# A gated cross-attention block on one core: the order of the first two batches' preparation, of the FFN weight and of the last batch's statistics

**Trace summary.** How to read it: one execution, slowest core, us unless ns; L and a number is a source line. 1 busy time by engine, 2 the same in 40 slices (tenths; PEclk the granted TensorE clock), 3 DMA queues, 4 the chain that set the end, 5 groups by cost and what they waited for, 6 DMA issues and landing times.

```text
span 302.4 us, 9683 instructions
## 1 busy us (share of the span) xinstructions
PE 273.1 (90%) x3269; PEld 194.9 (64%) x3269; DVE 229.3 (76%) x796; ACT 181.2 (60%) x452; POOL 175.3 (58%) x424
## 2 busy tenths in 40 slices
PE   8459769999999999999999999999999999998841
PEld 7236446766767676767777776777676767766520
DVE  1624947686888888898979797889787988986443
ACT  1344256654767676767676766767676767666510
POOL 3344655452768676676757575757675857544220
PEclk9956999999999999999999999999999999999975
DMA  7965794973463546455455445545546334400101
GB/s 217 126 126 157 193 230 126 264 188 87 105 183 105 156 125 172 118 127 153 111 166 132 131 126 142 141 122 147 144 113 173 104 106 106 134 1 3 34 0 33
DMA packets 37969, 38.74 MB, mean 128 GB/s; under 512 B 17712, under 2 KB 35488, under 8 KB 37920
## 3 DMA queue, kind: packets, MB, share of 16 engines
q1 hardware_dynamic: 37920, 38.12, 48.8%
HBM read 11.57 MB, written 1.84 MB: 44 GB/s over the span
## 4 chain that ended last, share of the span: by engine, by line
PE 61%; DVE 9%; DMA 8%; issue 8%; POOL 5%; ACT 5%; SPq 4%; POOLq 0%; ACTq 0%; DVEq 0%
PE job_ps L358 21%; PE o_ps L358 11%; PE st_ps L358 11%; PE rows_ps L358 10%; DMA q_stack<-m_t 4%; DVE masked_scores L718 4%; DMA bo_row<-bo_in 4%; PE job_ps L371 4%; SPq L279 2%; ACT p_t L564 2%; PE job_ps L399 2%; ACT k_part L579 2%; PE job_ps L420 1%; DVE q_low L826 1%; PE job_ps L406 1%
## 5 line engine op out<-in xcount | busy, mean ns | idle before, releaser
L718 DVE CUSTOM_DVE_ANT_0 masked_scores<-rows_ps,penalty 112x375 bf16<-112x375 f32 x256 | 131.3, 544 | 32.0 <-PE rows_ps L358 31.4
L564 ACT ACTIVATE p_t<-st_ps 128x448 f32<-128x448 f32 (+1 forms) x192 | 103.6, 542 | 40.0 <-PE st_ps L358 39.5
L358 PE MATMUL rows_ps<-k_stack,q_stack 96*112 96x375 bf16 x256 | 76.3, 338 | 1.7 <-DVE row_max L718 1.3
L358 PEld LDWEIGHTS st_ps<-q_stack,k_stack 99*128 99x128 bf16 x768 | 55.5, 99 | 28.7 <-ACT p_t L564 6.7
L358 PE MATMUL st_ps<-q_stack,k_stack 99*128 99x112 bf16 x768 | 69.4, 212 | 3.8 <-DMA q_stack<-m_t 1.8
L358 PE MATMUL job_ps<-ctx_sb,wq_sb 128*128 128x375 f32 x128 | 50.9, 523 | 0.2 <-DVE scale_row L884 0.2
L358 PE MATMUL o_ps<-p_t,v_ones 128*17 128x112 f32 (+1 forms) x1536 | 50.2, 261 | 0.1
L358 PEld LDWEIGHTS rows_ps<-k_stack,q_stack 96*112 96x112 bf16 x256 | 29.0, 128 | 20.1 <-issue 8.6
L358 PEld LDWEIGHTS o_ps<-p_t,v_ones 128*17 128x17 f32 (+1 forms) x1536 | 33.4, 97 | 11.7 <-issue 6.6
L960 POOL TENSOR_TENSOR k_part<-k_rest,k_part 128x375 bf16<-128x375 f32 x32 | 28.6, 894 | 20.5 <-DVE k_part L727 16.6
L572 ACT ACTIVATE k<-job_ps,bq_sb 128x375 f32<-128x375 f32 x32 | 18.4, 575 | 32.6 <-PE job_ps L358 32.5
(11 more groups left out here) (98 smaller groups left out, 388.2 us busy)
## 6 DMA issues: line engine op xcount, KB each, us to landing
k_stack<-k_part SPq DMA_DIRECT2D x96, 192.0 KB, 3.0
ctx_sb<-ctx_t_in SPq DMA_DIRECT2D x16, 375.0 KB, 3.5
q_stack<-q_part SPq DMA_DIRECT2D x96, 56.0 KB, 2.4
mask_sb<-mask_in SPq DMA_DIRECT2D x4, 656.2 KB, 7.4
x_sb<-x_in SPq DMA_DIRECT2D x8, 224.0 KB, 3.6
out_dram<-final SPq DMA_DIRECT2D x7, 224.0 KB, 2.8
q_stack<-m_t SPq DMA_DIRECT2D x32, 5.2 KB
wq_sb<-wq_t_in SPq DMA_DIRECT2D x1, 256.0 KB, 2.6
```

The lines of the kernel that those rows point to most:

```text
L358: return nc.tensor.matmul(out_, lhs_t, rhs, start=start, stop=stop, skip_group_check=True)
L564: nc.scalar.activation(p_t[0:CHUNK[c], n % NP_, :], st_ps[n % NT][0:CHUNK[c], 0:G * S], ACT.Exp).then_inc(s_p, 1)
L718: nc.vector.tensor_tensor_reduce(out=masked_scores[:, r % NR, :], in0=rows_ps[r % NR][0:S, 0:KEYS], in1=penalty[:, b, 0:KEYS], scale=1.0, ...
```

**Starting point.**

| what | before |
|---|---|
| time, median of 3 runs (lowest to highest) | 302.62 us (302.0 to 302.72) |
| the profiled execution: its own time, its span | 304.17 us, 302.4 us |
| TensorE busy | 273.1 us (90%) |
| VectorE / ScalarE / GpSimd busy | 229.3 / 181.2 / 175.3 us |
| granted TensorE clock, 0 to 10, 15 to 25, 30 to 290 us | 1.00, 0.50, 1.00 |
| first row scores of batch 0 on TensorE | 28.21 us |
| transposed scores of batch 0 after the wait for its row maxima | 39.65 us |
| to landing, loads of the start (issue to landing) | bo_row 11.2 us, ones rows of the key stack 9.7 us, masks 7.9 us, x 3.9 us |

**Reference program.**

```python
def attention(q, k, v, mask, Wq, bq, Wo, bo):
    qh, kh, vh = (split_heads(z @ Wq.T + bq) for z in (q, k, v))
    scores = einsum('bhqd,bhkd->bhqk', qh, kh) / sqrt(DK)
    p = softmax(where(mask == 0, -1e9, scores))
    return merge_heads(p @ vh) @ Wo.T + bo

def ffn(lhs, rhs):                 # int8, scales by row of lhs and column of rhs
    ls, rs = absmax(lhs, 2) / 127, absmax(rhs, 0) / 127
    return (round(lhs / ls) @ round(rhs / rs)) * ls * rs

x = x + tanh(g_xattn) * attention(layernorm(x), ctx, ctx, mask, Wq, bq, Wo, bo)
x = x + tanh(g_ffn) * ffn(layernorm(x), ffn_rhs)
```

**Change tried.** Batch 0's query chain (statistics, normalise, transpose, projection, copy, parts, stores) is put ahead of its key chain, and x is the first load. Batches 0 and 1 are prepared in straight-line sequences of their own on ScalarE, VectorE and GpSimd instead of by the unit tables; the gate, which needs `bo_row`, moves behind both batches' key copies. The masks come in groups of 1, 3, 4, 4 and 4 batches instead of four of 4. The FFN weight is loaded in period 0 and quantised in three pieces in period 1, its transposes and scale row are jobs of period 2. In period 16 VectorE computes the last batch's residual, spread, centring and scale at unit 4, ahead of the FFN scaling of batch 14; `to_int` takes one operation less in its chain. TensorE's warm-up has 8 products instead of 10.

```diff
+    GROUPS = ((0, 1), (1, MB)) + tuple((b, b + MB) for b in range(MB, NB, MB))
...
-        FIRST_JOBS = {4: [("k0", 3)], 5: [("k1", 3)], 6: [("xt", 3)], 10: [("qp", 3)]}
-        ONCE_JOBS = {(0, 0): [("f0", 0)], (0, 8): [("f1", 0)], (1, 3): [("f2", 0)],
-                     (1, 6): [("f3", 0)], (-2, 0): [("rt", 0)], (-2, 7): [("sc", 0)]}
+        FIRST_JOBS = {4: [("xt", 3)], 5: [("qp", 3)], 6: [("k0", 3)], 10: [("k1", 3)]}
+        SECOND_JOBS = {1: [("k0", 3)], 2: [("k1", 3)], 3: [("xt", 3)], 4: [("qp", 3)],
+                       6: [("v0", 2)], 7: [("v1", 2)], 8: [("v2", 2)]}
+        ONCE_JOBS = {(0, 0): [("f0", 0)], (0, 8): [("f1", 0)], (1, 1): [("f2", 0)], (1, 6): [("f3", 0)],
+                     (2, 0): [("rt", 0)], (2, 4): [("sc", 0)]}
         PERIODS = range(-3, NB + 2)
         START = PERIODS[0]
 
         LAST_JOBS = {3: [("ot", -1)], 4: [("nt", -1)], 5: [("wo", -1)], 7: [("q8", -2)], 8: [("ff", -2)]}
 
         def jobs_at(t, u):
-            table = FIRST_JOBS if t == START else LAST_JOBS if t == NB else JOBS
+            table = {START: FIRST_JOBS, START + 1: SECOND_JOBS, NB: LAST_JOBS}.get(t, JOBS)
             return [(k, t + lag) for k, lag in table.get(u, []) if 0 <= t + lag < NB] + ONCE_JOBS.get((t, u), [])
 
-        PENALTY_UNITS = ((-2, 8), (0, 5), (0, 11), (1, 3))
-        MASK_LOADS = {(-1): (1,), 0: (2, 3)}
-        MIN_UNITS = ((0, 1), (0, 9), (1, 4), (1, 7))
-        WEIGHT_UNIT, ROWS_UNIT, SCALE_UNIT = (-3, 7), (-2, 1), (-2, 7)
+        PENALTY_UNITS = {(-1, 9): 1, (0, 5): 2, (0, 11): 3, (1, 2): 4}
+        MASK_LOADS = {-2: (1,), -1: (2,), 0: (3, 4)}
+        MIN_UNITS = ((0, 1), (0, 9), (1, 1), (1, 7))
+        WEIGHT_UNITS, ROWS_UNIT, SCALE_UNIT = ((1, 0), (1, 4), (1, 8)), (2, 0), (2, 4)
         FIRST_BRANCHED = 2
-        WARM_UP = 10
+        WARM_UP = 8
...
+            load_x(0)
             sp.dma_start(wq_sb[:], wq_t).then_inc(s_wq, 16)
             load_ctx(0)
             sp.dma_start(bq_sb[:], bq).then_inc(s_wq, 16)
-            load_x(0)
-            sp.dma_start(rhs_sb[:], rhs_t).then_inc(s_rhs_w, 16)
             load_ctx(1)
             load_masks(0)
             sp.dma_start(gates[:, 0:1], g_xattn.partition_broadcast(S)).then_inc(s_gates, 16)
             sp.dma_start(gates[:, 1:2], g_ffn.partition_broadcast(S)).then_inc(s_gates, 16)
             sp.dma_start(bo_row[:], bo.partition_broadcast(S)).then_inc(s_gates, 16)
+            for part in (HI, MID, LO):
+                fill_q(0, part)
+            for part in (HI, MID, LO):
+                fill_k(0, part)
             sp.wait_ge(s_const, 3)
             for i in range(TERMS, STACK):
                 sp.dma_start(k_stack[i:i + 1, :, :, :, :].rearrange("p j h a n -> p (j h a n)"),
                              ones_bf[:, :]).then_inc(s_ones, 16)
             for t in PERIODS:
-                if has(t + 2):
+                if has(t + 2) and t + 2 >= 1:
                     fill_k(t + 2, HI)
                     fill_q(t + 2, HI)
                 if has(t):
                     max_rows(t, 1)
-                if has(t + 2):
+                if has(t + 2) and t + 2 >= 1:
                     fill_k(t + 2, MID)
                     fill_q(t + 2, MID)
                     fill_k(t + 2, LO)
                     fill_q(t + 2, LO)
+                if t < 0 and has(t + 1):
+                    max_rows(t + 1, 0)
+                for i in MASK_LOADS.get(t, ()):
+                    load_masks(i)
                 if 2 <= t + 4 < NB:
                     load_ctx(t + 4)
                 if t % 2 == 0 and 1 <= (t + 4) // 2 < NB // 2:
                     load_x((t + 4) // 2)
-                if has(t + 1):
-                    max_rows(t + 1, 0)
-                for i in MASK_LOADS.get(t, ()):
-                    load_masks(i)
                 if t == 0:
                     sp.dma_start(wo_sb[:], wo_t).then_inc(s_wo, 16)
+                    sp.dma_start(rhs_sb[:], rhs_t).then_inc(s_rhs_w, 16)
+                if t >= 0 and has(t + 1):
+                    max_rows(t + 1, 0)
                 b = t - 2
...
-            for t in PERIODS:
+            y_copy(0)
+            q_copy(0)
+            k_copy(0, 0)
+            k_high(0, 0)
+            k_copy(0, 1)
+            k_high(0, 1)
+            k_copy(1, 0)
+            k_high(1, 0)
+            k_copy(1, 1)
+            k_high(1, 1)
+            y_copy(1)
+            gate()
+            q_copy(1)
+            for c in range(KC):
+                v_copy(0, c)
+            for t in PERIODS[2:]:
                 for u in range(UNITS):
                     n = UNITS * t + u
                     if 0 <= n < UNITS * NB:
                         exp(n)
-                    if t == START:
-                        if u == 4:
-                            k_copy(t + 3, 0)
-                            k_high(t + 3, 0)
-                        if u == 5:
-                            k_copy(t + 3, 1)
-                            k_high(t + 3, 1)
-                        if u == 6:
-                            y_copy(t + 3)
-                            gate()
+                    if t < 0 and u == 0:
                         continue
...
-                settle(nc.vector.reciprocal(inv_scale[:, :], row_scale[:, b % 2:b % 2 + 1]))
-                nc.vector.tensor_tensor(to_int[:, :], inv_scale[:, :], rstd2[:, :], ALU.mult).then_inc(s_toint, 1)
+                nc.vector.tensor_scalar(row_scale[:, b % 2:b % 2 + 1], amax_n[:, :], 1.0 / INT8_MAX, None, ALU.mult)
+                settle(nc.vector.reciprocal(inv_scale[:, :], amax_n[:, :]))
+                nc.vector.tensor_scalar(to_int[:, :], inv_scale[:, :], rstd2[:, 0:1], INT8_MAX,
+                                        ALU.mult, ALU.mult).then_inc(s_toint, 1)
...
+            x_statistics(0)
+            normalise(0)
+            q_mid(0)
+            k_mid(0, 0)
+            k_mid(0, 1)
+            x_statistics(1)
+            make_penalties(0)
+            normalise(1)
+            k_mid(1, 0)
+            k_mid(1, 1)
+            for t in PERIODS[2:]:
                 for u in range(UNITS):
                     heads = list(heads_in(u)) if has(t + 1) else []
-                    if u == (4 if t < NB else 1) and has(t - 1):
+                    if u == 4 and has(t - 1) and t < NB:
                         divide_by_sum(t - 1)
-                    if u == (10 if t < NB else 4) and has(t - 1):
+                    if u == 10 and has(t - 1) and t < NB:
                         gated_residual(t - 1)
                     for h in heads:
                         max_of_row(t + 1, h)
                     if u == 1 and has(t + 3):
                         x_statistics(t + 3)
+                    if u == 1 and t == NB:
+                        divide_by_sum(t - 1)
                     if u == 2 and has(t - 2):
                         round_rows(t - 2)
-                    if u == 3 and has(t + 2):
+                    if u == 3 and has(t + 2) and t + 2 >= 2:
                         k_mid(t + 2, 1)
                     if u == 4 and has(t + 2):
                         q_mid(t + 2)
+                    if u == 4 and t == NB:
+                        gated_residual(t - 1)
+                        spread_of_x1(t - 1)
+                        centre(t - 1)
+                        quant_scale_last()
                     if u == 6 and has(t + 3):
                         normalise(t + 3)
                     if u == 7 and has(t - 2):
@@ -913,20 +952,22 @@
                             add_up_last()
                     if u == 10 and has(t + 3):
                         k_mid(t + 3, 0)
-                    if u == 10 and has(t - 1):
+                    if u == 10 and has(t - 1) and t < NB:
                         spread_of_x1(t - 1)
-                    if u == 11 and has(t - 1):
+                    if u == 11 and has(t - 1) and t < NB:
                         centre(t - 1)
-                    if u == 11 and t - 1 == NB - 1:
-                        quant_scale_last()
                     if (t, u) in PENALTY_UNITS:
-                        make_penalties(PENALTY_UNITS.index((t, u)))
+                        make_penalties(PENALTY_UNITS[(t, u)])
                     if (t, u) in MIN_UNITS:
                         lowest_penalty(MIN_UNITS.index((t, u)))
                     if (t, u) == MIN_UNITS[-1]:
                         mask_flag()
-                    if (t, u) == WEIGHT_UNIT:
-                        ffn_weight()
+                    if (t, u) == WEIGHT_UNITS[0]:
+                        ffn_weight_scale()
+                    if (t, u) == WEIGHT_UNITS[1]:
+                        ffn_weight_round()
+                    if (t, u) == WEIGHT_UNITS[2]:
+                        ffn_weight_int()
...
+            rstd_of_x(0)
+            q_rest_of(0)
+            q_low_of(0)
+            for a in range(DC):
+                k_rest_of(0, a)
+            for a in range(DC):
+                k_low(0, a)
+            rstd_of_x(1)
```

(43 more changed lines are left out.)

**Estimate beforehand.** TensorE was taken to set the pace in the middle, chains of small steps at start and end. 302.6 - 5 (start) - 1.5 (end) + 1.2 (weight) = 297.3; predicted 297.0 us, range 292.5 to 300.5.

**Outcome.** The kernel now needs 3.8% more time.

The changed kernel took 313.94 us (median of four runs, 313.52 to 315.87) against 302.67 us for the kernel before: a ratio of 1.0379, 95% interval 1.0333 to 1.0424. Executions more than 1.5% above the fastest of their kernel on the same chip are left out of every median and ratio here. The profiled execution has a span of 312.0 us against 302.4 us. The two traces can be cut at the same events: the first transposed scores of batch 0 on TensorE, and ScalarE's copies of the finished heads (`o_t<-o_ps`) of single batches.

What follows compares the result with a forecast made beforehand.

Steps and rivals of the forecast that it cites:

- 5 (start): Before batch 0's first score products: row scores start some 7 us earlier, part lost again to late loads, counted 5 us gained.
- 1.5 (end): Behind the last output projection: residual, spread and centring come before batch 14's FFN scaling; counted 1.5 us gained.
- 1.2 (weight): Period 1: the FFN weight's quantising, added in three lumps, holds up row maxima a little; 1.2 us lost.
- The last key part of batch 0: At the start: estimated to land at about 20 to 21, so row scores start some 7 us earlier.
- batch 1's projections are done while batch 0's parts are split and stored: At the start on TensorE: takes these projections, 4.03 us, from in front of the first row scores.
- batch 2's x: At the start: queued with ctx behind three slow ones loads, wanted by VectorE after three heads; cuts 7 us to 5.
- The way to the other side: Batch 2's late x and ctx stall VectorE, cancelling the start's gain; lumps cost 3 us in period 1: 304; slower 0.06.

**Why the prediction was wrong.**

**The main cause has no term in the predicted sum.** The sum was 302.6 - 5 (start) - 1.5 (end) + 1.2 (weight) = 297.3, against 313.94 us measured, and it put period 0, the stretch from batch 0's first transposed scores to the copy of its heads, at nothing. That is the step that failed. The change also reorders SyncE's queue there: the store of batch 1's first row maxima, without which batch 1's transposed scores can't begin, now stands behind two mask loads, ctx, x, wo and the FFN weight, 2.4 MB, where only ctx and x, 0.6 MB, stood ahead of it before. It was issued at 56.94 us, 2.6 us after the maxima were ready, and landed at 64.33 us; TensorE idled 5.73 us and then worked at a granted clock of 0.50 until 70 us. Period 0 took 28.20 us instead of 20.08: 8.12 of the 9.60 us by which the profiled span grew. With nothing but this store put behind the two mask loads and wo in the kernel before, the time rose from 300.75 to 309.19 us.

**Putting the store back alone did not give the time back**, and that belongs to the cause: it took 311.96 us where the kernel before took 300.75, and VectorE then waited 2.5 us for masks and 3.3 us for the FFN weight out of the same backlog, with TensorE idle 5.2 us behind it; period 0 was 20.07 us again, but period 1, from there to the copy of batch 1's heads, 26.90 instead of 18.85. With the store first and the weight's load moved to the start, where SyncE had nothing to issue, it took 307.32 us, where the kernel before took 300.97; with only the weight's load moved, 310.88 us. So with both waits gone some 6 us were left. Of these, period 1 held 4.36 us, with a wait of 2.4 us for masks and the weight's work behind it; which of the two costs how much was not tried apart.

The Trainium skill, page "DMA: Bandwidth & Descriptors", section "Queues, rings and completion order", says that SyncE has one ring on each DMA engine, that descriptors are consumed in ring order on each, and that a later one may still finish its write before an earlier one. The trace fits this: the weight, issued at 56.45 with 7.6 us to landing, was there at 64.05 us, and the store issued behind it at 64.33; it shows landings only, and not the order in which a DMA engine took them up.

**The start: the query came early, the gain did not.** The prediction had row scores 7 us earlier, reduced to a gain of 5 us for late loads. The query was indeed copied 6.6 us earlier (10.65 instead of 17.25), but row scores began only 1.84 us earlier (26.37 instead of 28.21; the prediction's 28.37 is the end of the piece in front of them), and the transposed scores 1.63 us later. Even this flatters the change: the start of the kernel before, the same code, was traced again in the run of that kernel with the store late. There the granted clock rose to 1.00 at 24 us, where the first trace has it from 28, and row scores began at 26.30 and transposed scores at 37.90 us; four traces of the changed start, two of them with the weight's load in it, have 25.8 to 26.4 and 40.61 to 41.28. Three things ate the gain. The last key part of batch 0, estimated to land at about 20 to 21 us, was issued at 18.87 and took 5.6 us to land, until 24.5. Next, the step "batch 1's projections are done while batch 0's parts are split and stored" held for the keys only: TensorE waited 4.5 us, until 21.27, for batch 1's normalised x; its granted clock was 0.50 in the stretch from 20 to 35 us, and batch 1's query projection and batch 0's value transposes stood ahead of the row scores. Last, VectorE waited 3.56 us for batch 2's x; the prediction named this wait and took off 2 us for all of it. Loading that x and ctx early, with the store first in both, made the transposed scores start 5.25 us sooner (40.68 to 35.43): this one term was worth 5 us and not 2.

**The weight's work: near the figure by luck.** Predicted 1.2 us lost; periods 1 and 2 are 0.89 and 0.77 us longer. That is with the late store in place: VectorE stood idle 7.36 us for row scores while the weight landed, and waited neither for it nor for masks. In four kernels with the store first, periods 1 and 2 together took 3.0 to 8.8 us more than in the kernel before. This holds waits for masks and, where the weight's load stayed late, for the weight; what the quantising costs by itself no run shows.

**The end: right, at most in full.** Predicted 1.5 us gained by computing the last batch's statistics before the FFN scaling of batch 14; from VectorE's start on the residual to its start on rounding it took 3.35 us instead of 4.73 (291.71 to 296.44, and 302.35 to 305.70). All six traces with the new end have 3.35, and a second trace of the old one has 4.29, so 0.9 to 1.4 us. The whole stretch from the last copy of heads to the end fell from 15.43 to 13.89 us, but it scatters: 13.86 to 15.25 in the six, 14.46 in the second old one.

**The way to the other side was the wrong one.** The prediction's route to a slower kernel was VectorE, stalled by late x and by the weight's lumps, with 304 us. The start did come out no earlier than before, as that route said, but this was 1.63 of the 9.60 us. With store, weight, x and ctx all moved out of the way the kernel took 301.85 us, no measurable difference from the 300.97 us of the kernel before (ratio 0.9973 to 1.0085). Its start was 2.6 to 4.4 us earlier than in the two traces of the old start, and periods 1 and 2 gave back 3.0 us: VectorE still waited 1.9 us for masks there and did the weight's scaling directly behind it.

**What to carry to other kernels.**

In a queue that works in program order, look for the small transfer that the next stage waits for, and add up the bytes that a reordering puts ahead of it: here 5.2 KB behind 2.4 MB, where it had been 0.6 MB. Read a diff of the issuing engine line by line for every period, not only for the one that it is about. When a backlog has several waiters, freeing one shows the next, so move or spread the loads before judging the order. Trace the unchanged start or end of a kernel more than once before pricing it: here the same code differed by 1.75 us at batch 0's transposed scores.

**What the runs showed that was not expected.**

A store of row maxima took 2.00 us to land when little stood ahead of it (39.14 to 41.14 us in the changed kernel), 7.39 us behind 2.4 MB, and 10.99 us in the kernel before with the store behind its loads, 2.2 MB, so the bytes ahead alone do not give the time. Issuing was slower too: SyncE took 2.34 us to issue the two mask loads of period 0 in the changed kernel, and 0.95 us for the two in the kernel before. Full DMA engines were not the reason: their busy share was 0.53 and 0.47 from 52 to 54 and from 54 to 56 us. What held the issue is not shown. Behind the wait of 5.73 us another 2.2 us were lost, in a stretch at a granted clock of 0.50.
